# Filling half of the attention slots through DRAM instead of by TensorE, and moving the convolution's products ahead of the score ring

## The chip, the cores and the metric

The kernel runs on eight cores of one Trainium2 chip, which stand on two dies of four. Every core executes the same program on its own slice of the rows. The metric is the device time in microseconds of the slowest core. Each core has TensorE (PE, matrix products), VectorE (DVE), ScalarE (ACT), GpSimd (POOL) and SyncE (SP, which here issues all DMAs). The engines run their own instruction lists in order and meet at semaphores.

## The reference

Two layers over `x` of shape (2, 1024, 128). Layer 0 is a gated causal attention plus two feed-forward paths. Layer 1, which the change concerns, normalises the result and runs two attentions of 16 heads of 8 channels, an expert layer (8 experts, two per row, weighted by gates) and a 3-tap depthwise convolution ahead of one of the attentions. In outline:

```python
x3 = layernorm(x1)                      # rows after layer 0
# first attention (16 heads of 8), feeds the experts
q, k, v = x3 @ Wq, x3 @ Wk, x3 @ Wv
ctx = softmax(q @ k.T / sqrt(8)) @ v    # per head, over all 1024 rows
o1 = layernorm(x3 + ctx @ Wo + bo) ...  # then routing and eight experts
# second attention, on convolved rows
y = conv(x3); q2, k2, v2 = split(y @ (qkv + pe @ qkv))
out = x1 + attention(q2, k2, v2) @ ao + experts(o1)
```

## The kernel before

Cores 0 to 3 hold batch 0 and cores 4 to 7 batch 1. Every core computes layer 0 for all 1024 rows of its batch, in two blocks of 512 rows (`BLOCKS`), and layer 1's queries for its own 256 rows (`OWN`) only. The constants `pick(c)` are 1 for the core's own chunk and 0 for the other three.

Order on TensorE. First the feed-forward and attention work of layer 0, as a list of units (`FIRST`, `EARLY`, `BESIDE`, `TAIL`). `TAIL` ends with the second MLP products, `("m2", 0)` and `("m2", 1)` (helper `last`, L816). VectorE adds each to `x_tok` (L470), takes statistics (L379, L382) and normalises (`layer1_norm`, L387) into `stage`. POOL takes the root for block 0 (L1579), ScalarE that for block 1 (L1277). `keys_values` then turns the normalised rows (L795), computes keys, queries and values; the core's own query rows are selected by 8 products with picked identities (`picked_ident`, L986).

Keys and queries of the first attention are needed as float32 products of bf16 matrices. So `split_rest` (L594 to L596) splits each into three bf16 parts, and six pairs of parts (`PRODUCTS`) are stacked on 48 rows: a slot, one for each head, two heads on one 128-row tile. TensorE fills the slots: `fill_slots` (L1015 for keys, L1023 for queries) multiplies 0/1 selection matrices with the parts, and ScalarE copies the result out of PSUM into `kslot[0]` and `qslot[0]` (L1458, L1464). There are 20 fillings (`SLOTS`), three before the ring and 17 in it.

The ring: for every head and query tile TensorE computes scores over all 1024 keys (`peak_scores`, L1089) into one of two pairs of PSUM banks, and VectorE takes their maximum (`find_peak`, L641); 64 peaks in all, 8 for each of eight groups (`ALL_G`; groups 0 to 3 are the first attention, 4 to 7 the second). When a group's 8 peaks are done, POOL splits its maxima in three bf16 parts (`split`, L1637 to L1641), TensorE turns them (L1096), VectorE copies them (L648), and SyncE writes them by two DMAs (L1728) into spare rows of the query slots, so that the group's key scores come out with the maximum taken off. `RING_START` is 8 peaks, the turn of group 0, and 3 peaks (`AHEAD` is 11); `FILLS` says how many fillings follow each of the 12.

The step loop: 64 steps, 8 for each group. In step t TensorE computes the key scores of step t+1 (L1111), one peak or two (in the steps of `TWO_PEAKS`), and the sums over values (L1125); ScalarE takes the exponentials (L1510). `beside` puts further work behind chosen steps: the second attention's keys (`conv_keys`, L1042) behind steps 2 and 3, values (`conv_values`, L1054) behind 4 and 5, queries (`conv_queries`, L1064) behind 6, all through PSUM bank 6 with a copy by ScalarE, and the transposes of the core's rows for the residual (`turn_own`, L1173) behind 9. The convolution itself (`convolve`, VectorE) is done before the ring. SyncE stores its keys and queries to DRAM behind group 1's maxima and loads them into the second slots piece by piece (L1717, L1719).

Of the kernel before, what the change touches and what calls it, by code (L numbers as in the profile page):

```python
# [56 lines left out]
SLOTS = [("k", 0, 0), ("q", 0, 0), ("k", 1, 0), ("k", 0, 1), ("k", 1, 1)]  # L57
for _g in range(1, GROUPS):
    SLOTS += [("k", s, u) for u in (2 * _g, 2 * _g + 1) for s in range(2)] + [("q", 0, _g)]
SLOTS_OF = [3, 10, 15, 20]  # L60
FIRST_PAIRS = 5


AHEAD = 11
FILLS = (1, 1, 1, 1, 1, 1, 1, 4, 1, 2, 1, 2)
# [129 lines left out]
def build(nc, t, out):  # L195
    ctx = ExitStack()
    with ctx:
# [6 lines left out]
        def flat(a):  # L204
# [71 lines left out]
        sel_k, sel_q = (a.bitcast(BF16) for a in (hid0[0][:, 0:PARTS * PAIRS * P // 2], hid0[1][:, 0:PARTS * PAIRS * P // 2]))  # L276
        picked_ident = sb("picked_ident", [P, CHUNKS * P])[:, :]
# [18 lines left out]

        landed = {n: sem("in_" + n) for n in NDMA}
# [15 lines left out]
            "l_var l_rs l_n l_t_psum l_t_kept own_ready lk_ready lq_ready lv_ready k_hi_kept q_hi_kept k_parts_kept own_psum slots_ready slots_kept picked own_t_psum "  # L313
# [7 lines left out]
        b_stored, stored = sem("b_stored"), sem("stored")  # L321
        slots_loaded = [sem(f"slots_loaded{g}") for g in range(GROUPS)]
# [50 lines left out]
        def _(dve):  # L373
# [56 lines left out]
            def unit(kind, n, k=0):  # L430
# [30 lines left out]
                elif kind == "x2":  # L461

                    dve.wait_ge(S["av_kept"], BT * (n + 1))
                    stats(n, xn_of[n], "m_var")
                    link(v.tensor_tensor(x_tok[:, blk(n)], x_tok[:, blk(n)], xn_tok[:, blk(n)], ALU.add))
                    normalise(n, xn_of[n], n1_of[n], "m_rs", n + 1, "m_n")
                elif kind == "m2":

                    dve.wait_ge(S["m2_ready"], n + 1)
                    v.tensor_tensor(x_tok[:, blk(n)], x_tok[:, blk(n)], ps[:, bank, :], ALU.add).then_inc(S["m2_kept"], 1)  # L470
                    dve.wait_ge(S["m2_kept"], n + 1)
                    stats(n, x_of[n], "l_var")
                    if n == 0:
                        layer1_norm(0)

            def layer1_norm(s):
# [3 lines left out]
                else:  # L480
                    first_norm(s, x_of[s], lambda j: stage[:, s, tile(j)], 5, "l_n")
# [137 lines left out]
            split_rest(0, 0, "q_hi_kept", ps[:, 0, OWN:2 * OWN], q_parts, slice(0, OWN), "q_parts_kept")  # L619
            split_rest(1, 1, "k_hi_kept", ps[:, 1, :], k_parts, blk(1), "k_parts_kept")  # L620
            convolve(1)
            def add_bias():

                dve.wait_ge(S["own_t_psum"], 1)
                v.tensor_tensor(tiled(xb_own), tiled(ps[:, 6, 0:OWN]), rep("bo", OT), ALU.add).then_inc(S["xb_ready"], 1)
# [98 lines left out]
            def expert_bias():  # L724
# [5 lines left out]
            beside = {9: (add_bias,),  # L730
                      36: (lambda: heads_out(0),), 45: (expert_norm,), 47: (expert_normed,), 49: (keep_out1,),
# [58 lines left out]
        def _(pe):  # L790
# [21 lines left out]
            def last(bank, src, weights, ready):  # L812

                for j in range(BT):
                    for fc in range(FC):
                        ins = mm(ps[:, bank, tile(j)], src[:, fc * BLK + j * P:fc * BLK + (j + 1) * P],  # L816
                                 weights[:, fc * D:(fc + 1) * D], start=fc == 0, stop=fc == FC - 1)
                ins.then_inc(S[ready], 1)

            def unit(kind, n, k=0):  # L820
# [62 lines left out]
                elif kind == "m2":  # L883
                    pe.wait_ge(S["m1_done"], FC * (n + 1))
                    last(bank, mlp_h[n], w0[:, W0["m2"]:W0["m2"] + HID], "m2_ready")
# [82 lines left out]

            def keys_values(s):

                pe.wait_ge(landed["w1"], 16)
                pe.wait_ge(S["l_n"], s + 1)
                if s:
                    pe.wait_ge(S["m2_kept"], BLOCKS)
                if s == 0:
                    turn(0, lambda j: stage[:, 0, tile(j)]).then_inc(S["l_t_psum"], 1)
# [3 lines left out]
                else:  # L980

                    pe.wait_ge(S["picked"], CHUNKS)
                    for i in range(OT):
                        for c in range(CHUNKS):
                            n = OT * c + i
                            ins = mm(ps[:, 0, tile(i)], stage[:, n // BT, tile(n % BT)], picked_ident[:, tile(c)],  # L986
                                     start=c == 0, stop=c == CHUNKS - 1)
                    ins.then_inc(S["own_psum"], 1)
                    turn(7, lambda j: stage[:, 1, tile(j)]).then_inc(S["l_t_psum"], 1)
                    pe.wait_ge(S["own_ready"], 1)  # L990
                    mm(ps[:, 0, OWN:2 * OWN], wcol("q"), x3_own, start=True, stop=True).then_inc(S["lq_ready"], 1)
                    pe.wait_ge(S["l_t_kept"], 2)
                    pe.wait_ge(S["k_parts_kept"], 1)
# [9 lines left out]
            def fill_slots(first, end):  # L1003

                for i in range(first, end):
# [4 lines left out]
                    if kind == "k":  # L1010
                        pe.wait_ge(landed["sel_k"], 16)
                        pe.wait_ge(S["k_parts_kept"], s + 1)
                        for part in range(PARTS):
                            at = (part * PAIRS + u) * P
                            ins = mm(ps[:, bank, :], sel_k[:, at:at + P], k_parts[:, part, blk(s)], start=part == 0,  # L1015
                                     stop=part == PARTS - 1)
                    else:
                        pe.wait_ge(landed["sel_q"], 16)
                        pe.wait_ge(S["q_parts_kept"], 1)
                        for m in range(2):  # L1020
                            for part in range(PARTS):
                                at = (part * PAIRS + 2 * u + m) * P
# [4 lines left out]
            for units in TAIL:  # L1027
                for u in units:
                    unit(*u)
# [28 lines left out]
            def conv_queries():  # L1058

                pe.wait_ge(S["bv_kept"], 2)  # L1060
                pe.wait_ge(S["picked"], 2 * CHUNKS)
# [763 lines left out]
```

## Time and profile before

| | |
|---|---|
| median of 3 runs | 316.78 us (316.49 to 317.01) |
| profiled execution | 316.8 us |
| span of its slowest core | 315.0 us |
| spans of its cores | 312.8 to 315.0 us |
| busy over the span | PE 92%, DVE 61%, ACT 63%, POOL 16% |
| chain that ended last | PE 71%, DVE 13%, ACT 9%, waiting for nothing shown 3%, DMA 2% |

The span runs from the first to the last instruction of a core. The chain is followed back from the last instruction to what released it. A line number is one of the kernel before. Times in a timeline are microseconds from the span's start, so `159.47 0.79 PE` is an instruction, or a merged run of them, that starts at 159.47 and takes 0.79 us; what stands in square brackets at the end is how long the engine had been idle, and for whom.

### The profile page before, as it was taken

The page shows a single profiled execution, that of the slowest core. Times are in us where ns is not written, and L with a number is a line of the kernel's source. Part 1 is how long each engine was busy: PE and PEld are TensorE (multiplying, and loading weights), DVE is VectorE, ACT ScalarE, POOL GpSimd, SP SyncE. Part 2 cuts the span into 40 slices and gives each one's busy share as a digit, 9 for nine tenths or more (in the row PEclk, how much of TensorE's full clock was granted, in tenths as well). Part 3 has the DMA queues.
Part 4 walks back from the last instruction along what each step waited for, and adds up shares of the span by engine and source line. Part 5 has one row for each costly group of instructions (what it writes and reads, how often), then busy time and mean ns, then how long its engine had stood idle before and what let it go on. Part 6 is the DMA issues. An engine that isn't in the chain of part 4 may idle for free.

```text
span 315.0 us, 4777 instructions; the slowest of 8 cores (312.8 to 315.0 us)
## 1 busy us (share of the span) xinstructions
PE 289.0 (92%) x1754; PEld 163.9 (52%) x1768; DVE 193.0 (61%) x358; ACT 198.4 (63%) x366; POOL 50.1 (16%) x87
## 2 busy tenths in 40 slices
PE   7999989968999997998889799999999898989993
PEld 2555534535554555866534345543434444448993
DVE  4868994996407110445977485688888994514214
ACT  2579866754634727344467766667778889885452
POOL 0092050030005004210422610101101102000000
PEclk9999999999999999999979999999999999999998
DMA  6985010000003000062000081100100000000000
GB/s 138 321 274 128 2 62 37 0 2 0 0 0 102 0 0 1 2 205 63 1 1 0 1 256 49 19 11 4 22 5 2 2 1 3 0 2 0 3 0 17
DMA packets 11367, 13.67 MB, mean 43 GB/s; under 512 B 5192, under 2 KB 8272, under 8 KB 10960
## 3 DMA queue, kind: packets, MB, share of 16 engines
q1 hardware_dynamic: 11344, 13.37, 15.0%
q8 instruction: 14, 0.23, 0.3%
q14 instruction: 9, 0.07, 0.1%
HBM read 12.86 MB, written 0.46 MB: 42 GB/s over the span
## 4 chain that ended last, share of the span: by engine, by line
PE 71%; DVE 13%; ACT 9%; issue 3%; DMA 2%; SPq 0%; ACTq 0%; DVEq 0%
PE ps L809 14%; PE ps L1089 7%; PE ps L1111 6%; PE ps L1125 6%; ACT qk L1510 6%; PE ps L1194 5%; PE ps L816 5%; PE ps L1244 4%; PE ps L802 4%; PE ps L1015 3%; DVE neg_m L641 3%; PE ps L945 2%; PE ps L881 2%; PE ps L923 2%; DMA cst<-in_consts 2%
## 5 line engine op out<-in xcount | busy, mean ns | idle before, releaser
L641 DVE TENSOR_REDUCE neg_m<-ps 128x1 f32<-128x1024 f32 x64 | 75.9, 1221 | 19.6 <-PE ps L1089 19.4
L1510 ACT ACTIVATE qk<-ps 128x512 f32<-128x512 f32 (+1 forms) x128 | 73.1, 600 | 17.5 <-PE ps L1111 17.0
L809 PE MATMUL ps<-we,wf 128*128 128x512 f32 x128 | 57.6, 595 | 1.2 <-ACT we L1304 1.2
L809 PEld LDWEIGHTS ps<-we,wf 128*128 128x128 f32 x128 | 23.3, 190 | 26.6 <-issue 25.8
L1270 ACT ACT_TABLE_LOAD x23 | 29.5, 1283 | 1.1 <-PEq L1818 0.7
L1111 PE MATMUL ps<-qslot,kslot 128*128 128x256 bf16 x128 | 24.4, 275 | 1.3 <-issue 1.3
L1111 PE MATMUL ps<-qk,kslot 128*128 128x256 bf16 x128 | 23.0, 275 | 0.4
L1111 PEld LDWEIGHTS ps<-qslot,kslot 128*128 128x128 bf16 x128 | 10.2, 97 | 20.4 <-ACT qk L1510 8.4
L1125 PE MATMUL ps<-qk,wf 128*32 128x256 f32 x256 | 20.5, 391 | 0.0
L1546 ACT ACTIVATE qk<-ps,cols 128x256 f32<-128x256 f32 x32 | 12.9, 474 | 11.7 <-PE ps L1194 11.7
L1089 PE MATMUL ps<-kslot,qk 128*128 128x512 bf16 x58 | 17.8, 380 | 1.7 <-DVE neg_m L641 1.1
L1089 PE MATMUL ps<-kslot,qslot 128*128 128x512 bf16 x57 | 18.0, 392 | 1.4 <-ACT kslot L1458 0.9
L802 PE MATMUL ps<-big,wf 128*128 128x512 f32 x32 | 15.3, 604 | 2.6 <-issue 2.6
L1194 PE MATMUL ps<-stage_t,we 128*128 128x256 f32 x64 | 16.4, 389 | 0.0
L554 DVE TENSOR_REDUCE nm<-ps 128x1 f32<-128x128 f32 (+7 forms) x8 | 6.1, 759 | 16.6 <-PE ps L925 16.5
L765 DVE SCALAR_TENSOR_TENSOR stage<-ps,gates,stage 128x128 f32<-128x128 f32 x14 | 4.3, 347 | 19.0 <-PE ps L1244 19.0
L1244 PEld LDWEIGHTS ps<-we,qk 128*128 128x128 f32 x128 | 15.3, 192 | 0.3
L1244 PE MATMUL ps<-we,qk 128*128 128x128 f32 x128 | 15.4, 275 | 0.0
L1015 PE MATMUL ps<-big,we 128*128 128x512 bf16 x47 | 13.8, 408 | 1.5 <-DVE big L596 1.0
L1111 PEld LDWEIGHTS ps<-qk,kslot 128*128 128x128 bf16 x128 | 9.7, 98 | 10.6 <-ACT qk L1510 5.1
L1637 POOL CAST m_split<-neg_m 128x8 bf16<-128x8 f32 x8 | 1.5, 191 | 85.3 <-DVE neg_m L641 85.3
L1458 ACT ACTIVATE kslot<-ps,cst 128x512 bf16<-128x512 f32 x16 | 11.0, 688 | 5.4 <-PE ps L1015 5.2
(235 smaller groups left out, 457.8 us busy)
## 6 DMA issues: line engine op xcount, KB each, us to landing
we<-in_L_ffn_We SPq DMA_DIRECT2D x2, 1024.0 KB, 7.2
wf<-in_wf SPq DMA_DIRECT2D x1, 1280.0 KB, 17.6
rot<-in_rot SPq DMA_DIRECT2D x1, 1024.0 KB, 12.8
wf<-in_wf SPq DMA_DIRECT2D x1, 1024.0 KB, 15.5
w<-in_w SPq DMA_DIRECT2D x1, 960.0 KB, 10.1
we<-in_sel_k SPq DMA_DIRECT2D x1, 768.0 KB, 5.3
we<-in_sel_q SPq DMA_DIRECT2D x1, 768.0 KB, 5.1
w<-in_w SPq DMA_DIRECT2D x1, 580.0 KB, 12.3
```

The costliest lines, as they stand in the source:

```text
L641: v.tensor_reduce(neg_m[:, g % 2, at:at + 1], pair, AX.X, ALU.max, negate=True).then_inc(S["ring_free"], 1)
L802: ins = mm(ps[:, b, :], wf[:, WF[w] + fc * P:WF[w] + (fc + 1) * P], xn_t[:, blk(n)], start=True, stop=True)
L809: ins = mm(ps[:, bank, :], wf[:, at:at + P], src[:, blk(fc)], start=fc == 0, stop=fc == FC - 1)
L816: ins = mm(ps[:, bank, tile(j)], src[:, fc * BLK + j * P:fc * BLK + (j + 1) * P], weights[:, fc * D:(fc + 1) * D], start=fc == 0, stop=fc ...
L1015: ins = mm(ps[:, bank, :], sel_k[:, at:at + P], k_parts[:, part, blk(s)], start=part == 0, stop=part == PARTS - 1)
L1089: ins = mm(ps[:, bank + f, :], qslot[a][:, own_slot(h), tile(qt)], kslot[a][:, h // 2, blk(f)], start=True, stop=True)
L1111: ins = mm(ps[:, score_bank(n), pair * OWN:(pair + 1) * OWN], kslot[a][:, h // 2, tile(s)], qslot[a][:, own_slot(h), :], start=True, stop= ...
L1125: ins = mm(ps[VW * i:VW * (i + 1), 7, 0:OWN], va[a][:, s, GH * (g % GROUPS) + i, :], probs_of(a, step, (i % 2) * 2 * OWN + (i // 2) * OWN, ...
L1194: ins = mm(ps[:, 2 * (e % 2) + half, m * OWN:(m + 1) * OWN], we1[:, at:at + P], o1_t, start=True, stop=True)
L1244: ins = mm(ps[:, bank, tile(j)], qk[:, e % 2, fc * OWN + j * P:fc * OWN + (j + 1) * P], we2[:, at:at + D], start=fc == 0, stop=fc == FC - 1)
L1270: nc.scalar.add_instruction(mybir.InstLoadActFuncSet(name=nc.get_next_instruction_name(), act_func_set_id=TABLES[name], ins=[], outs=[]))
L1510: fn(probs_of(a, step, par * 2 * OWN, 2 * OWN), ps[:, score_bank(n), :], ACT.Exp, scale=HEAD_SCALE[a]).then_inc(S["probs_done"], 1)
```

## The change

- Slots of heads 8 to 15 (groups 2 and 3) are no longer filled by TensorE. SyncE stores the parts of these 64 channels to DRAM in slot order (18 DMAs: keys of block 0, queries, keys of block 1) and loads whole slots back (4 DMAs). The first peak of group 2 waits for them. `SLOTS` keeps 10 entries, and the selection matrices are half as wide.
- The convolution's keys, values and queries are computed in the ring's start (`CONV_AT`), not behind steps 2 to 6, on TensorE and ScalarE.
- The core's query rows are no longer selected and copied first: `own_wq` holds four copies of the query weights, each times `pick(c)`, and four products add up. The core's rows for the residual are selected by POOL (`own_rows`, now called twice), so `turn_own` and `add_bias` go.
- The MLP product of block 1 reports each of its four row tiles, in two PSUM banks in turn, and VectorE adds and takes statistics tile by tile (`last_rows`). The transposes of block 0 stand ahead of it, and those of block 1 follow tile by tile (`normed_turned`).
- POOL sets `kslot[0]`'s upper half to ones at the start, the second values (`va[1]`) right behind the root of the second block, and the second query slots behind the maxima of group 1.

```diff
-SLOTS_OF = [3, 10, 15, 20]
+SLOTS = [("k", 0, 0), ("q", 0, 0), ("k", 1, 0), ("k", 0, 1), ("k", 1, 1),
+         ("q", 0, 1), ("k", 0, 2), ("k", 1, 2), ("k", 0, 3), ("k", 1, 3)]
+SLOTS_OF = [3, 10]
+FILLED = PAIRS // 2
-FILLS = (1, 1, 1, 1, 1, 1, 1, 4, 1, 2, 1, 2)
+FILLS = (1, 1, 0, 1, 1, 1, 1, 1, 0, 0, 0, 0)
+CONV_AT = {2: ("keys", 0), 7: ("keys", 1), 9: ("values", 0), 10: ("values", 1), 11: ("queries", 0)}
...
+            def last_rows(bank):
+                for j in range(BT):
+                    row = x_of[1](j)
+                    dve.wait_ge(S["m2_ready"], 2 + j)
+                    v.tensor_tensor(row, row, ps[:, 3 if j % 2 else bank, tile(j)], ALU.add).then_inc(S["m2_kept"], 1)
+                    dve.wait_ge(S["m2_kept"], 2 + j)
+                    link(v.bn_stats(st[:, 1, j, :], row))
+                    ins = v.bn_aggr(mv[:, 1, j, :], st[:, 1, j, :])
+                ins.then_inc(S["l_var"], 1)
...
+            def normed_turned(s):
+                for j in range(BT):
+                    pe.wait_ge(S["l_n"], s + 1 + (j if s else 0))
+                    ins = nc.tensor.transpose(ps[:, (0, 7)[s], tile(j)], stage[:, s, tile(j)], ident)
+                ins.then_inc(S["l_t_psum"], 1)
...
-                    pe.wait_ge(S["picked"], CHUNKS)
-                    for i in range(OT):
-                        for c in range(CHUNKS):
-                            n = OT * c + i
-                            ins = mm(ps[:, 0, tile(i)], stage[:, n // BT, tile(n % BT)], picked_ident[:, tile(c)],
-                                     start=c == 0, stop=c == CHUNKS - 1)
-                    ins.then_inc(S["own_psum"], 1)
-                    turn(7, lambda j: stage[:, 1, tile(j)]).then_inc(S["l_t_psum"], 1)
-                    pe.wait_ge(S["own_ready"], 1)
-                    mm(ps[:, 0, OWN:2 * OWN], wcol("q"), x3_own, start=True, stop=True).then_inc(S["lq_ready"], 1)
+                    for c in range(CHUNKS):
+                        ins = mm(ps[:, 0, OWN:2 * OWN], own_wq[:, tile(c)], x3_t[:, c * OWN:(c + 1) * OWN], start=c == 0,
+                                 stop=c == CHUNKS - 1)
+                    ins.then_inc(S["lq_ready"], 1)
...
-            for units in TAIL:
-                for u in units:
-                    unit(*u)
+            for u in [*TAIL[0], *TAIL[1]]:
+                unit(*u)
+            normed_turned(0)
+            for u in TAIL[2]:
+                unit(*u)
...
+                    elif g < len(SLOTS_OF):
+                        pe.wait_ge(S["slots_kept"], SLOTS_OF[g])
                     else:
-                        pe.wait_ge(S["slots_kept"], SLOTS_OF[g])
+                        pe.wait_ge(p_loaded, 16 * 4)
...
             inverse_root(1, "m_var", 2, EPS0, "m_rs")
+            pool.wait_ge(S["av_ready"], KT)
+            g.memset(va[1], 1.0).then_inc(S["values_set"], 1)
             inverse_root(0, "l_var", 1, EPS0, "l_rs")
-            pool.wait_ge(S["av_ready"], KT)
-            pool.wait_ge(S["conv_scaled"], 1)
-            g.memset(va[1], 1.0).then_inc(S["values_set"], 1)
-            pool.wait_ge(S["m2_ready"], BLOCKS)
-            pool.wait_ge(S["conv_scaled"], 2)
-            g.memset(words(qslot[1]), 0.0).then_inc(S["slots_set"], 1)
...
+            def store_parts(dram, side, parts, ready, n, at):
+                sp.wait_ge(S[ready], n)
+                by_product = dram.rearrange("(h m j) t -> m h j t", h=HEADS // 2, j=HD)
+                for m, pair in enumerate(PRODUCTS):
+                    sp.dma_start(by_product[m][:, :, at], parts[P // 2:P, pair[side], at]).then_inc(p_stored, 16)
+            def load_parts():
+                sp.wait_ge(S["slots_set"], 3)
+                sp.wait_ge(p_stored, 16 * 3 * N_PRODUCTS)
+                by_parity = lambda dram: dram.rearrange("(u p r) t -> p r u t", u=PAIRS - FILLED, p=2)
+                for par in range(2):
+                    rows = slice(64 * par, 64 * par + MROW)
+                    sp.dma_start(kslot[0][rows, FILLED:PAIRS, :], by_parity(kp_dram)[par]).then_inc(p_loaded, 16)
+                    sp.dma_start(qslot[0][rows, par * PAIRS + FILLED:(par + 1) * PAIRS, :], by_parity(qp_dram)[par]
+                                 ).then_inc(p_loaded, 16)
+            store_parts(kp_dram, 1, k_parts, "k_parts_kept", 1, blk(0))
+            store_parts(qp_dram, 0, q_parts, "q_parts_kept", 1, slice(0, OWN))
+            store_parts(kp_dram, 1, k_parts, "k_parts_kept", 2, blk(1))
+            load_parts()
             for g in range(ALL_G):
                 sp.wait_ge(S["ring_free"], RING_AT["turn", g] + 1)
```

## Rows read from the trace of the kernel before

**Rows 1.** Cores: span and mean granted TensorE clock.

```profile
core 0: 312.9 us, clock 1.000
...
core 2: 315.0 us, clock 0.992
```

**Rows 2.** Windows of core 0: busy time by engine, granted clock, DMA.

```profile
160.00:165.00 5.00, 5.00 (x25) 2.27 (x24) 5.00 (x5) 3.80 (x6) 0.00 (x0) 1.00 0.00 0
...
178.00:200.00 22.00, 22.00 (x216) 11.11 (x215) 14.70 (x14) 13.85 (x26) 0.97 (x5) 1.00 0.40 112
```

**Rows 3.** The same windows of core 2, ahead of the ring and at its start.

```profile
155.00:160.00 5.00, 2.50 (x15) 1.12 (x14) 4.45 (x8) 2.71 (x6) 2.06 (x2) 0.97 0.01 2
160.00:165.00 5.00, 5.00 (x17) 1.96 (x16) 3.50 (x3) 2.90 (x4) 0.00 (x0) 0.68 0.00 0
```

**Rows 4.** Timeline of TensorE on core 2: start, us, instruction, count, idle before.

```profile
141.89 3.81 PE L816 MATMUL ps<-w,qk 128*128 128x128 f32 x32 [0.87 <-ACT qk L1318]
...
159.47 0.79 PE L1089 MATMUL ps<-kslot,qslot 128*128 128x512 bf16 x2 [0.87 <-ACT kslot L1458]
```

**Rows 5.** Timeline of TensorE on core 0, the ring's start.

```profile
159.11 0.59 PE L1089 MATMUL ps<-kslot,qslot 128*128 128x512 bf16 x2 [0.87 <-ACT kslot L1458]
...
170.47 0.23 PE L1096 MATMUL ps<-ident_b,m_split 128*24 128x128 bf16 x1
...
177.71 0.60 PE L1111 MATMUL ps<-qslot,kslot 128*128 128x256 bf16 x4 [1.33 <-issue]
```

**Rows 6.** Pieces of the chain of waits, core 2: start, us, what.

```profile
163.91 0.65 PE ps L1015 x3
...
201.42 0.57 PE ps L1125 x8
202.96 0.57 PE ps L1125 x8
```

**Rows 7.** Timeline of TensorE on core 2, steps 2 to 6.

```profile
185.89 1.12 PE L1042 MATMUL ps<-big,w 128*128 128x512 f32 x2
...
191.33 1.15 PE L1054 MATMUL ps<-w,big 128*64 128x64 f32 x32
...
196.58 1.99 PE L1064 MATMUL ps<-big,rot 128*128 128x256 f32 x8
```

**Rows 8.** Timeline of VectorE on core 2, 141 to 155 us.

```profile
141.26 1.11 DVE L387 TENSOR_SCALAR stage<-big,mv,rs 128x128 f32<-128x128 f32 x4 [1.56 <-POOL rs L1579]
145.73 0.69 DVE L470 TENSOR_TENSOR big<-big,ps 128x512 f32<-128x512 f32 x1 [3.36 <-PE ps L816]
...
148.32 1.11 DVE L387 TENSOR_SCALAR stage<-big,mv,rs 128x128 f32<-128x128 f32 x4
...
152.44 0.75 DVE L607 SCALAR_TENSOR_TENSOR big<-big,cols 128x511 f32<-128x511 f32 x1
...
153.72 1.68 DVE L595 CAST big<-stage 128x256 bf16<-128x256 f32 x1
```

**Rows 9.** One line by itself: durations in ns, shortest, median, longest.

```profile
L595 DVE CAST big<-stage x3: 427/428/1684, 150.1 to 156.5; 128x512 bf16<-128x512 f32 x2, 128x256 bf16<-128x256 f32 x1
```

**Rows 10.** Timeline of VectorE on core 0, group 0's peaks.

```profile
159.74 9.14 DVE L641 TENSOR_REDUCE neg_m<-ps 128x1 f32<-128x1024 f32 x8 [0.48 <-PE ps L1089]
```

**Rows 11.** Timeline of POOL on core 2.

```profile
130.03 1.04 POOL L1579 TENSOR_TENSOR rs<-sd,half 128x4 f32<-128x4 f32 x1
...
151.74 3.51 POOL L1612 MEMSET big<- 128x4096 bf16 x1 [10.60 <-DVE big L603]
```

**Rows 12.** Timeline of SyncE on core 2: DMA issues.

```profile
173.03 1.66 SPq L1728 DMA_DIRECT2D qslot<-m_t  x2
...
222.56 0.32 SPq L1719 DMA_DIRECT2D kslot<-kb_dram  x1
```

**Rows 13.** DMA issues by size, us from issue to landing.

```profile
we<-in_L_ffn_We SPq DMA_DIRECT2D x2, 1024.0 KB, 7.2
...
kb_dram<-big SPq DMA_DIRECT2D x1, 256.0 KB, 2.1
```

More of the change, by code:

```diff
@@ L810, in hidden, with last @@
                 ins.then_inc(S[ready], 1)
-            def last(bank, src, weights, ready):
+            def last(bank, src, weights, ready, other=None):
                 for j in range(BT):
+                    if other and j >= 2:
+                        pe.wait_ge(S["m2_kept"], j)
                     for fc in range(FC):
-                        ins = mm(ps[:, bank, tile(j)], src[:, fc * BLK + j * P:fc * BLK + (j + 1) * P],
+                        ins = mm(ps[:, other if other and j % 2 else bank, tile(j)], src[:, fc * BLK + j * P:fc * BLK + (j + 1) * P],
                                  weights[:, fc * D:(fc + 1) * D], start=fc == 0, stop=fc == FC - 1)
-                ins.then_inc(S[ready], 1)
+                    if other or j == BT - 1:
+                        ins.then_inc(S[ready], 1)
             def unit(kind, n, k=0):
@@ L1209, in _ @@
                 filled += FILLS[i]
+                if i in CONV_AT:
+                    kind, half = CONV_AT[i]
+                    if kind == "keys":
+                        conv_keys(half)
+                    elif kind == "values":
+                        conv_values(half)
+                    else:
+                        conv_queries()
             pe.wait_ge(S["lv_kept"], 2)
@@ L1499, in conv_queries @@
                 fn(q_b, ps[:, 6, 0:OWN], ACT.Copy).then_inc(S["bq_kept"], 1)
+            filled = FIRST_SLOTS
+            for i in range(len(RING_START)):
+                fill_slots(filled, filled + FILLS[i])
+                filled += FILLS[i]
+                if i in CONV_AT:
+                    kind, part = CONV_AT[i]
+                    if kind == "keys":
+                        conv_keys(part)
+                    elif kind == "values":
+                        conv_values(part)
+                    else:
+                        conv_queries()
             def exps(g, s):
@@ L1604, in _ @@
                     S["picked"], 1)
+            for c in range(CHUNKS):
+                g.tensor_scalar(own_wq[:, tile(c)], wcol("q"), pick(c), None, ALU.mult).then_inc(S["picked"], 1)
             pool.wait_ge(S["h2_ready"], BLOCKS * FC)
@@ L1779, in selections @@
 def selections(side):
[L1782 removed]
+    ones = np.zeros((P, PARTS, FILLED, P), np.uint16)
     for m, parts in enumerate(PRODUCTS):
[L1784 removed]
+        for head in range(2 * FILLED):
             u, par = divmod(head, 2)
```

104 lines of the change are left out of this document (52 added, 52 removed).

## The prediction

> **What bounds the kernel now.** I read the cores first [rows 1]: core 2 needs 315.0 us, core 0 only 312.9. The profiled run took 316.8, its slowest core's span and 1.8 us around it; the median shown is 316.78, so the sum starts from 316.8. Next the windows of both cores: between 160 and 165 us core 0 has the full TensorE clock and runs 25 matmuls [rows 2]; core 2 has 0.68 on average, most of the stretch at the lower level, 1.2 GHz, and runs 17 [rows 3]. That fall is what core 2 has more, 2.1 us, and it sets the reported time. Ahead of it TensorE had little to do: it stood for ScalarE's fillings, the last time 0.87 us before the first peak at 159.47 [rows 4].
>
> The chain of waits and the timelines then show three stretches. First, from the end of the MLP's last matmuls (start 141.89, 3.81 long [rows 4]) to the first peak (159.47, called R) the chain runs along VectorE, which works without a stop from 148.32 on. Second, the ring's start, from R to the first key scores (X), is 177.71-159.11=18.6 us on core 0 [rows 5]: 11 peaks, 17 fillings, a turn, and at its end 1.33 us in which TensorE waits for ScalarE's last filling. Third, in the step loop TensorE is busy 22.00 of 22.00 us [rows 2] at 1.54 us a step with one peak [rows 6]. What it issues there shows in full.
>
> **Stretch one.** The transposes of block 0's normalised rows move ahead of the last MLP matmuls. These started at 141.89 [rows 4]; the transposes need the normalisation that ends at 141.26+1.11=142.37 [rows 8] and take some 0.5 themselves, so the matmuls start at 142.9, 1.0 late, and end at 146.7. In return the sum and the statistics go tile by tile beside them. From addition (145.73) to normalisation (148.32) VectorE needed 2.59 us [rows 8], 2.0 of it addition and statistics of four tiles; one tile is an estimated 0.75, so 1.25 come back. I take 0.1 as the balance. TensorE's new query product (eight matmuls of the form that takes 1.99 [rows 7], in place of the selection and one product) stays beside VectorE, which has the first keys' remainder and the first convolution until about 153.2.
>
> Then VectorE's cast of the queries' remainder: 1.68 us, while the same line takes 0.43 for twice the columns [rows 9]. It lasts until POOL's memset of the second values (151.74 to 155.25 [rows 8, 11]) ends. That memset moves to about 131.1, behind POOL's root [rows 11]; the one for the second queries goes behind the second maxima. The cast becomes about 0.28, 1.4 less, and all that follows hangs on it: the keys' remainder, the third filling, the first peak. The Trainium skill (GPSIMD Engine Reference, section 1, Specifications) says that POOL shares its SBUF interfaces with VectorE's instructions in a 2-port mode and with those of two SBUF inputs; by it the cast waits too, and its 1.68 agrees; the instruction of two SBUF inputs at 152.44 [rows 8], which by the page would be held as well, ran in 0.75 in the midst of the memset, and there the measurement decides. Together R comes 1.5 us earlier, at 158.0 on core 2.
>
> **Stretch two.** Of the ring's 17 fillings 7 are left; the convolution's products come in, which take 1.12 twice, 1.15 twice and 1.99 [rows 7], in starts 1.05, 1.05, 1.08, 1.08 and 1.92 or 6.2 us. Up to group 0's last peak TensorE then has 6 fillings of 0.65 [rows 6], 8 peaks of 0.43 (two matmuls where a filling has three) and one key product: 8.4 us. VectorE's eight peaks take 9.14 [rows 10] and stay the bound, so the turn stays at R+11.4 [rows 5]. Behind it: turn and three peaks 1.5, values 2.2, queries 1.9, and 0.4 twice for waiting, since all convolution products use one bank that ScalarE must empty: 6.3. X is at R+17.7 instead of R+18.6: 0.9 less. X is then near 175.7. If TensorE waits for nothing there it is 1.7 less, if each of the three empties costs 1.0 it is 1.3 more.
>
> **Stretch three.** The five products leave steps 2 to 6 and the two transposes of the core's rows leave step 9: 6.2 [rows 7] and an estimated 0.25, 6.45 us of an engine that never rests. Two things take some back. With seven peaks in steps 0 to 3 VectorE needs 7 times 1.14 [rows 10], 8.0 us, for TensorE's 7.5 or so: 0.2 are lost (0 to 0.5). And group 1's maxima: turn in step 4 at about X+9, copy, SyncE's two issues (1.66 [rows 12]), landing about 2.1 behind an issue, as the small store does [rows 13]: X+13.3, for key scores due at X+12.8. The products had covered that. I take 0.5 (0 to 1.5). Net 5.75 less.
>
> **The path through DRAM.** 18 stores of 64 or 32 KB and 4 loads of 98 to 393 KB (983 KB each way) enter SyncE's queue ahead of group 0's maxima and of the 2 MB of expert weights. Sources are ready at 151.1, 154.4 and 156.1. Such an issue costs between 0.32 and 0.83 us [rows 12]. At 0.32 the stores are out at 158.0, landed at 160.1, the loads issued at 161.4 and landed after at most 7.2 (what 1024 KB took beside another such transfer [rows 13]), 168.6: hidden. At 0.83 for each they run from 151.1 to 166.0, landed 168.1, loads issued 171.4, landed 178.6, the maxima behind them: key scores 3 us late. I take the low end, as the convolution's pieces, whose form is like the stores', cost that [rows 12]. Group 2's peaks need the loads at step 3, 181.5, later than either. POOL's selections of the core's rows lie between two splits each, where POOL is idle; ScalarE's first keeping waits for one at step 8, long after. The extra memset comes at the start, in place of the four products that made the picked identities. Both cost nothing; should a selection reach into the next split, its maxima come late by so much.
>
> **Sum.** 316.8 - 1.5 - 0.9 - 5.75 = 308.65, with the clock as it was. Now the clock: from 155 to 160 us TensorE was busy 2.50 of 5 us [rows 3], and then the clock fell. Now the query filling no longer waits for the cast, and of the 2.5 us of standing about 1.3 are left ahead of R. Core 0 kept its clock even before [rows 1, 2]. I take it that none falls: 2.1 less, **306.5**.
>
> **The rivals.**
> - *The clock still falls* on at least one core before or within the ring, where waits for the turn and the shared bank are left. For it: core 2 fell, and half of the gap ahead of the fall is still there. Then 308.6.
> - *POOL's memset in its new place blocks VectorE.* At 131.1 it starts with the normalisation (131.17) for which TensorE has 1.2 us of other work. For it: the 1.68 us cast. Against it: a product with a pointer scalar ran beside the old memset at 152.44 without being held [rows 8]. If it is held until 134.6, TensorE loses 2.4: 308.9.
> - *The maxima wait behind the DRAM transfers*, 3 us as above: 309.6.
> - *VectorE bounds the first ten steps.* 14 peaks at 1.14 are 16.0 us for TensorE's 17; if every double step waits, 1.5 more: 308.0.
> - *Slower than before.* The 22 transfers run one behind the other on SyncE's queue instead of overlapping. At 2.1 each [rows 13] the last lands at 151.1+46=197, group 0's maxima at 200, and key scores start 24 us late: 330. It decides from 1.45 us per transfer on, when the maxima land 10.3 us late. Against it: a piece of the second attention takes SyncE 0.32 us to issue [rows 12], not 2. The Trainium skill (DMA: Bandwidth & Descriptors, Anatomy of one DMA) says that each DMA carries about 2 us whatever its size; by that rule, and without overlap, 22 small ones would be 44 us, much the same time. The 2.1 of the small store agrees with it as to one transfer; whether 22 overlap no row says.
>
> **Chances.** Forecast 0.50, clock falls 0.24, memset 0.06, DRAM wait 0.10, VectorE 0.06, serial 0.03, something else slower 0.01. The low end is no stall in the loop (0.7) and the matmuls' late start made good or a quicker ring start (1.3): 304.5. The high end is the clock's fall with a wait of 2.4 behind it: 311.0. Within 0.2%, about what can be told from no change here, would need 10 us of losses exactly: 0.01. Faster 0.95, slower 0.04.
>
> **What would show it.** Right: granted clock 1.00 on all cores between 155 and 170; the 256-column cast at 0.3; the first peak near 158.0, the first key scores near 175.7; steps 2 to 6 at 1.54 or 1.97 us; no wait before group 2's first peak. Wrong: TensorE standing before the first key scores for SyncE's transfer, a gap at step 7 above 1.5 us, the normalisation at 131.2 stretched to 134.6, or VectorE without pause through steps 0 to 9.

## The result, and the profile after

The changed kernel takes 326.8 us, the median of five executions (326.22 to 339.34); the kernel before took 316.89 beside it. The ratio is 1.030, with a 95% interval of 1.028 to 1.033: slower, where 306.5 and faster was forecast.

The first view is that of the cores. Its rows answer to [rows 1]. They are spans, and the execution took 1.8 us more than its longest, so the 306.5 forecast stands for a span of 304.7. Four cores need 306.5 to 308.3 us, 1.8 to 3.6 more than that, and the other four 324.

```profile
core 0: 324.4 us, clock 0.907
core 1: 324.2 us, clock 0.908
core 2: 306.7 us, clock 0.996
...
core 4: 324.4 us, clock 0.907
...
core 6: 306.5 us, clock 1.000
```

Both kinds of core stand on each die, and neighbours (0 and 1, 2 and 3, and so on) fare alike. In every one of the five executions at least two such pairs were slow, not always the same ones; once four cores were at 0.86 to 0.89 and took up to 337.6.

Windows of core 0 (busy by engine, then the granted clock) show when its clock went down and when it came back:

```profile
135.00:140.00 5.00, 4.70 (x38) 4.43 (x39) 1.84 (x4) 0.78 (x1) 0.00 (x0) 0.98 0.77 219
140.00:145.00 5.00, 4.34 (x12) 1.82 (x12) 2.65 (x13) 3.33 (x5) 1.27 (x2) 0.81 0.68 201
...
295.00:299.00 4.00, 4.00 (x24) 3.68 (x24) 2.96 (x4) 1.68 (x4) 0.00 (x0) 0.81 0.00 0
299.00:301.00 2.00, 2.00 (x13) 1.84 (x13) 0.61 (x2) 0.34 (x1) 0.00 (x0) 0.97 0.00 0
```

From 140 to 299 us it is 0.81, which is neither 1.00 nor the lower level of [rows 3]. A whole core's mean of 0.907 is what 159 us at 0.81 give; only one execution of each kernel has a trace, so in the others a pair "at 0.81" is one with a mean near 0.91. In that stretch an engine bound by nothing but this clock would lose 0.19 of 159, 30 us; core 0 lost 324.4-306.5=17.9 against core 6. In the step loop a step with one peak takes 203.38-201.56=1.82 us on core 0, 0.28 more than the 1.54 of full speed and less than the 0.36 that 0.81 alone would add. TensorE was busy for 151.53 of the 159 us; why the steps lose less than the clock does is not shown.

```profile
201.56 0.73 PE L1150 MATMUL ps<-qk,wf 128*32 128x256 f32 x8
...
203.38 0.74 PE L1150 MATMUL ps<-qk,wf 128*32 128x256 f32 x8
```

What happened just ahead of the fall is the same on all eight cores, those that kept their clock included. The timelines of POOL, VectorE and TensorE on core 0:

```profile
130.00 1.04 POOL L1612 TENSOR_TENSOR rs<-sd,half 128x4 f32<-128x4 f32 x1
130.99 3.51 POOL L1645 MEMSET big<- 128x4096 bf16 x1
```

```profile
131.14 4.01 DVE L393 TENSOR_SCALAR stage<-big,mv,rs 128x128 f32<-128x128 f32 x4 [1.32 <-POOL rs L1612]
...
143.17 1.11 DVE L393 TENSOR_SCALAR stage<-big,mv,rs 128x128 f32<-128x128 f32 x4 [1.56 <-POOL rs L1612]
```

```profile
129.81 3.73 PE L836 MATMUL ps<-wf,we 128*128 128x128 f32 x32
135.30 0.63 PE L813 MATMUL ps<-cst,stage 128*128 128x128 f32 x4 [1.75 <-DVE stage L393]
135.76 3.74 PE L836 MATMUL ps<-w,qk 128*128 128x128 f32 x32
139.33 4.34 PE L902 MATMUL ps<-stage_t,w 128*128 128x512 f32 x8
```

The second values' memset starts behind the root, 0.15 us ahead of the normalisation. The same four instructions take 4.01 us under it and 1.11 for the other block. TensorE, which needs the normalised rows, stands 1.75 us, restarts at 135.30, and within 5 us the clock of two pairs is down.

On a core that kept its clock, the forecast's stretches can be read. TensorE and VectorE of core 6, against [rows 4 to 6] and [rows 8 to 10]:

```profile
144.25 3.74 PE L836 MATMUL ps<-w,qk 128*128 128x128 f32 x32
...
159.18 0.59 PE L1115 MATMUL ps<-kslot,qslot 128*128 128x512 bf16 x2 [0.87 <-ACT kslot L1484]
...
170.39 0.23 PE L1122 MATMUL ps<-ident_b,m_split 128*24 128x128 bf16 x1 [1.35 <-POOL m_split L1675]
...
176.73 0.60 PE L1137 MATMUL ps<-qslot,kslot 128*128 128x256 bf16 x4
...
180.75 0.64 PE L1150 MATMUL ps<-qk,wf 128*32 128x256 f32 x8
...
182.29 0.64 PE L1150 MATMUL ps<-qk,wf 128*32 128x256 f32 x8
```

```profile
154.81 0.29 DVE L618 CAST big<-stage 128x256 bf16<-128x256 f32 x1
...
159.81 9.20 DVE L660 TENSOR_REDUCE neg_m<-ps 128x1 f32<-128x1024 f32 x8 [0.48 <-PE ps L1115]
```

The cast is down from 1.68 to 0.29, the first key scores come 176.73-159.18=17.55 us behind the first peak, and a step with one peak is 182.29-180.75=1.54. SyncE's queue on the same core, against [rows 12]: 18 stores, four loads, then group 0's maxima.

```profile
152.37 3.80 SPq L1769 DMA_DIRECT2D kp_dram<-big  x6
...
159.89 3.63 SPq L1769 DMA_DIRECT2D kp_dram<-big  x6
165.28 0.36 SPq L1778 DMA_DIRECT2D kslot<-kp_dram  x1
...
166.66 0.44 SPq L1779 DMA_DIRECT2D qslot<-qp_dram  x1
170.90 1.59 SPq L1791 DMA_DIRECT2D qslot<-m_t  x2
```

The queue is free at 167.1 and waits until 170.9 for the maxima: the path through DRAM delays nothing, and in the step loop TensorE never waits for a load.

### The profile page after: what moved, and what is told of

The parts are those of the page before. It is cut to its first block, busy times and chain, and to the rows that moved or that the text cites. A ratio compares the mean times of both kernels' runs of the same rounds, so it can differ in the third digit from the quotient of the medians.

```text
span 324.4 us, 4703 instructions; the slowest of 8 cores (306.5 to 324.4 us)
## 1 busy us (share of the span) xinstructions
PE 302.8 (93%) x1720; PEld 167.4 (52%) x1720; DVE 196.7 (61%) x360; ACT 191.2 (59%) x353; POOL 57.7 (18%) x96
## 4 chain that ended last, share of the span: by engine, by line
PE 77%; DVE 11%; ACT 6%; issue 2%; DMA 2%; POOL 1%; SPq 0%; ACTq 0%; DVEq 0%; POOLq 0%
PE ps L827 14%; PE ps L1115 10%; PE ps L1137 10%; PE ps L1150 8%; PE ps L1212 5%; PE ps L1270 4%; PE ps L836 4%; PE ps L820 3%; ACT qk L1544 3%; PE ps L968 2%; PE ps L946 2%; DMA cst<-in_consts 2%; PE ps L872 2%; DVE stage L393 2%; PE ps L1037 1%
## 5 line engine op out<-in xcount | busy, mean ns | idle before, releaser
L660 DVE TENSOR_REDUCE neg_m<-ps 128x1 f32<-128x1024 f32 x64 | 77.3, 1223 | 23.3 <-PE ps L1115 22.8
L1137 PE MATMUL ps<-qslot,kslot 128*128 128x256 bf16 x128 | 27.6, 306 | 0.0
L1137 PE MATMUL ps<-qk,kslot 128*128 128x256 bf16 x128 | 25.5, 305 | 0.2
L1150 PE MATMUL ps<-qk,wf 128*32 128x256 f32 x256 | 23.6, 445 | 0.0
L1115 PE MATMUL ps<-kslot,qslot 128*128 128x512 bf16 x64 | 22.2, 437 | 1.1 <-ACT kslot L1484 1.1
L1115 PE MATMUL ps<-kslot,qk 128*128 128x512 bf16 x64 | 22.4, 437 | 0.3 <-DVE neg_m L660 0.3
L1212 PE MATMUL ps<-stage_t,we 128*128 128x256 f32 x64 | 17.7, 412 | 0.0
L1137 PEld LDWEIGHTS ps<-qk,kslot 128*128 128x128 bf16 x128 | 10.5, 104 | 12.3 <-issue 5.3
L1212 PEld LDWEIGHTS ps<-stage_t,we 128*128 128x128 f32 x64 | 11.9, 201 | 2.4 <-issue 0.5
L1434 ACT ACTIVATE qk<-ps,nm 128x128 f32<-128x128 f32 (+7 forms) x8 | 5.9, 741 | 10.1 <-DVE nm L577 10.0
```

The costliest lines, as they stand in the source:

```text
L660: v.tensor_reduce(neg_m[:, g % 2, at:at + 1], pair, AX.X, ALU.max, negate=True).then_inc(S["ring_free"], 1)
L1115: ins = mm(ps[:, bank + f, :], qslot[a][:, own_slot(h), tile(qt)], kslot[a][:, h // 2, blk(f)], start=True, stop=True)
L1137: ins = mm(ps[:, score_bank(n), pair * OWN:(pair + 1) * OWN], kslot[a][:, h // 2, tile(s)], qslot[a][:, own_slot(h), :], start=True, stop= ...
L1150: ins = mm(ps[VW * i:VW * (i + 1), 7, 0:OWN], va[a][:, s, GH * (g % GROUPS) + i, :], probs_of(a, step, (i % 2) * 2 * OWN + (i // 2) * OWN, ...
L1212: ins = mm(ps[:, 2 * (e % 2) + half, m * OWN:(m + 1) * OWN], we1[:, at:at + P], o1_t, start=True, stop=True)
```

## The experiments

**The memset's place.** Two runs. The first puts the memset of the changed kernel back where the kernel before has it; the second gives the kernel before the early memset and nothing else.

```diff
 (changed kernel, "late")
             inverse_root(1, "m_var", 2, EPS0, "m_rs")
+            inverse_root(0, "l_var", 1, EPS0, "l_rs")
             pool.wait_ge(S["av_ready"], KT)
+            pool.wait_ge(S["conv_scaled"], 1)
             g.memset(va[1], 1.0).then_inc(S["values_set"], 1)
-            inverse_root(0, "l_var", 1, EPS0, "l_rs")
```

> The changed kernel with one thing undone: POOL's memset of the second values goes back behind the first convolution product. On the cores that keep the full clock, TensorE no longer stands 1.4 to 1.75 us ahead of the block-1 transposes (1.9 us less to the peaks), but the 256-column cast is held again (1.4 us more): spans of about 306 to 308 us. Theory 'memset or stand' (the early memset, by itself or by the stand it causes, is what brings the clock to 0.81 at 139 us): granted clock 0.99 or more on all cores, time 307.5 to 310. Rival 'dense schedule' (the tighter schedule as a whole brings it down, whatever POOL does): clock about 0.91 on at least one pair of cores, time 323 to 327.

> The kernel before with one thing of the change: POOL's memset of the second values at 131 us. Theory 'memset or stand': the normalisation is stretched from 1.1 to 4.0 us, TensorE stands 1.75 us, and 4 us later the clock falls to 0.81 on some pairs: time 332 to 338, mean clock about 0.91. Rival 'dense schedule': full clock, and only the stand less the cast's gain: 316.8 + 1.9 - 1.4 = 317.3.

Late: 311.91 us (310.79 to 312.37, four executions), ratio 0.984 (0.981 to 0.988), no core at 0.81. The cast is held again, and the short fall to 1.2 GHz ahead of the ring is back on some cores (mean clock 0.987). Early, in the kernel before: 334.87 us (334.58 to 334.98), pairs at 0.907 in six of six, while the cores that kept their clock need 313.3 to 314.5. VectorE's and TensorE's rows on core 2 of that run are those of the changed kernel:

```profile
131.22 4.01 DVE L387 TENSOR_SCALAR stage<-big,mv,rs 128x128 f32<-128x128 f32 x4 [1.32 <-POOL rs L1579]
```

```profile
135.38 0.63 PE L795 MATMUL ps<-cst,stage 128*128 128x128 f32 x4 [1.75 <-DVE stage L387]
```

So this one move costs 18 us with none of the rest of the change beside it.

**The memset or the stand.** Three runs take them apart: the memset with no stand, in the changed kernel and in the one before (it waits for the normalisation and then runs beside dense matmuls), and a stand with no memset, by pairs of small GpSimd operations ahead of the root (three pairs: TensorE stands 3.00 us; two: 1.65).

```diff
 (memset behind the normalisation)
+            pool.wait_ge(S["m_n"], 2)
             pool.wait_ge(S["av_ready"], KT)
             g.memset(va[1], 1.0).then_inc(S["values_set"], 1)
 (kernel before, stand only)
+            pool.wait_ge(S["m_var"], 2)
+            for _ in range(2):   # 3 in the first run
+                link(g.tensor_tensor(nrm[:, 1, 0:BT], half[:, 0:BT], half[:, 0:BT], ALU.add))
+                link(g.tensor_tensor(nrm[:, 1, BT:2 * BT], one_col[:, 0:1].to_broadcast([P, BT]), half[:, 0:BT], ALU.pow))
             inverse_root(1, "m_var", 2, EPS0, "m_rs")
```

> The changed kernel with POOL's memset of the second values still ahead of the MLP's end, but behind block 1's normalisation, so that it runs beside the same dense matmuls and holds nothing up. Tells the stand from the memset. 'Stand' (the standing and the restart of all cores together trips the clock): full clock, normalisation 1.1 us, spans near 304.6 us, time 306 to 308. 'Memset beside matmuls' trips it: clock about 0.91, time 322 to 325. 'Dense schedule': the same as the last, 322 to 325.

> The kernel before with six small extra POOL instructions on 4 columns ahead of the root of block 1, which delay it some 3 us so that TensorE stands about 2 us ahead of the block-1 transposes; no memset there. 'Stand': clock about 0.91, time 333 to 338. 'Memset beside matmuls' and 'dense schedule': full clock, 316.8 + 2 = 318.8.

> The kernel before with four small extra POOL instructions on 4 columns ahead of block 1's root: TensorE stands about 1.7 us ahead of the block-1 transposes, as in the changed kernel, but no memset runs there. 'Stand': the clock falls to 0.81 in nearly all executions, mean clock near 0.91, time 333 to 336. 'Memset beside matmuls' or 'memset and stand together': full clock, 318 to 319.

> The kernel before with the memset of the second values moved to 132.4 us, behind block 1's normalisation: it runs beside the same dense matmuls and holds nothing up. 'Stand': full clock, 316.8 - 1.4 for the cast that is no longer held = 315.4. 'Memset beside matmuls': mean clock near 0.91 on some pairs in most executions, 332 to 334.

The changed kernel with the memset behind the normalisation: 307.57 us, one execution of four at 325.25 with cores 0 and 1 at 0.907. The kernel before with it: 314.29 (314.17 to 314.52), six executions, none with a fall, ratio 0.993 (0.991 to 0.995); in place of a loss the quick cast and a full clock ahead of the ring are worth 2.5 us together. POOL and TensorE there, on core 5:

```profile
132.78 3.51 POOL L1611 MEMSET big<- 128x4096 bf16 x1 [1.28 <-DVE stage L387]
```

```profile
133.84 0.60 PE L795 MATMUL ps<-cst,stage 128*128 128x128 f32 x4
```

The stand of 1.65 us with no memset: 336.09 (335.45 to 355.02), pairs at 0.81 in seven of seven. The stand of 3.00: two executions at 321.1 and 321.8 with no 0.81, and two at 362 with four to six cores down. Its trace, of the execution at 321.1, shows one more thing: on core 5 the clock is at 0.50 from 138 to 140 us, and the first product behind the stand takes 5.37 us for 3.74.

```profile
136.53 5.37 PE L816 MATMUL ps<-w,qk 128*128 128x128 f32 x32
```

So behind the long stand a core can restart at the lower level, and that run says less about 0.81 than the shorter stand does. The memset is thus only the cause of the stand, and it is the stand that brings the fall on, given what else goes on there.

**How long a stand, and what runs beside it.** One pair of GpSimd operations in place of two; and the stand of 1.65 us with the 2 MB of expert weights, which in the kernel before are issued at 133.6 us and move their data from about 135 to 144, held back until the second MLP products of both blocks are done (issued at 148.18).

```diff
             sp.wait_ge(S["y_ready"], BLOCKS)
+            sp.wait_ge(S["m2_ready"], BLOCKS)
             load_first_layers(half)
             load_second_layers(0)
```

> The kernel before with one pair of small GpSimd operations ahead of block 1's root, so that TensorE stands some 0.5 us on every core before the transposes of the normalised tokens, a third of the stand that brought the granted clock to 0.81 in seven of seven executions. If any stand at this place does it, pairs of cores show 0.81 again in most executions and the time is 334 to 338 us. If the length of the stand matters, no core shows 0.81 and the time is the kernel's own plus the stand, 317.3 us. I expect the second, at 0.6.

> The kernel before with the same stand of 1.7 us (two pairs of small GpSimd operations), but the loads of the expert weights, 2 MB that land from 133 to 142 us beside the restarting matmuls, are issued only when both blocks' gated MLP inputs are done. Theory, the stand and the restart of TensorE on all cores together are enough: pairs of cores at 0.81 in nearly all executions, 334 to 338 us. Rival, the transfer beside the restart is needed: no core at 0.81 and 318.5 us, the kernel's own time plus the stand. I expect the first, at 0.8.

The single pair made TensorE stand only 0.28 us in place of the 0.5 expected; 317.34 us (316.08 to 319.88), ten executions, no 0.81. The second run went against the expectation, which had given 0.8 to a fall: 318.73 us (317.42 to 319.19), ten executions, and no core at 0.81 in any. That is the kernel's own time, 316.75, plus the stand and 0.3. Its windows (core 6) beside those of the run with the transfer (core 0), DMA rate at the end:

```profile
135.00:140.00 5.00, 4.23 (x37) 4.26 (x38) 1.92 (x5) 0.78 (x1) 0.00 (x0) 1.00 0.00 0
140.00:145.00 5.00, 4.13 (x14) 1.90 (x14) 3.06 (x13) 3.60 (x5) 1.27 (x2) 1.00 0.00 0
```

```profile
135.00:140.00 5.00, 5.00 (x39) 4.52 (x40) 1.80 (x4) 0.78 (x1) 0.00 (x0) 1.00 0.97 330
140.00:145.00 5.00, 4.13 (x15) 2.07 (x14) 2.30 (x12) 4.04 (x5) 1.27 (x2) 0.83 0.28 77
```

But the two had run on different chips. So both were tried on one chip: the stand with its transfer once more, and the changed kernel itself, early memset, stand and all, with its weights behind the second MLP products too (issued at 149.15). In both edits it is these products that are waited for, not the gated inputs that the expectations name.

```diff
 (changed kernel)
             sp.wait_ge(S["y_ready"], BLOCKS)
+            sp.wait_ge(S["m2_ready"], 1 + BT)
             load_first_layers(half)
```

> The kernel before with the stand of 1.7 us and its transfers where they were, once more, on the chip of the other kernel of this pair: in an earlier set seven of seven executions had pairs of cores at a granted clock of 0.81, on another chip than the one on which the kernel without the transfer had none in ten. If it was the transfer that made the difference: 0.81 again in most executions here, 334 to 338 us or more. If it was the chip: 318.5 us and no 0.81.

> The changed kernel as it is, with its early memset and the stand of 1.75 us, and the 2 MB of expert weights issued only when the last gated MLP input of block 0 is done, so that they land behind 147 us instead of from 133 to 142 us. If stand and transfer are needed together: no core at 0.81, and the time is that of the forecast's memset rival, 307.8 plus the stand of 1.75, 309 to 310 us. If the stand is enough: 326 to 327 us, as the changed kernel. If the late weights run into the stores and loads of the slots, half a microsecond to two more: 310 to 312 us.

The control: 335.14 us (334.63 to 335.91), pairs at 0.81 in seven of seven. The changed kernel with the weights later: 309.94 (309.67 to 310.67), ratio 0.979 (0.977 to 0.980), four executions, all cores at 0.995 or more. Its normalisation is held and its TensorE stands just as before, as core 5's timelines and window show:

```profile
131.63 4.01 DVE L393 TENSOR_SCALAR stage<-big,mv,rs 128x128 f32<-128x128 f32 x4 [1.31 <-POOL rs L1612]
```

```profile
135.79 0.63 PE L813 MATMUL ps<-cst,stage 128*128 128x128 f32 x4 [1.75 <-DVE stage L393]
```

```profile
140.00:145.00 5.00, 3.60 (x10) 1.33 (x10) 3.05 (x13) 3.58 (x5) 1.27 (x2) 1.00 0.00 0
```

One wait on SyncE's queue gives back 17 us: the fall that comes every time needs the stand and the transfer beside the restart together.

**The rest of the change.** With the memset in two halves in two gaps of POOL ahead of the root, neither cast nor normalisation is held. From that version, all twenty slots by TensorE (no DRAM); and the convolution's products back behind steps 2 to 6.

```diff
+            g.memset(va[1][:, 0:BT], 1.0)
             pool.wait_ge(S["av_ready"], KT)
+            g.memset(va[1][:, BT:KT], 1.0).then_inc(S["values_set"], 1)
             inverse_root(1, "m_var", 2, EPS0, "m_rs")
-            g.memset(va[1], 1.0).then_inc(S["values_set"], 1)
```

> The changed kernel with the memset of the second values cut in two and put in gaps of POOL ahead of block 1's root, at about 123 and 127 us, so that nothing waits for it, neither the normalisation nor the later cast. Theory 'stand' (a stand of TensorE of 1.75 us on all cores, followed by dense matmuls, is what lets the clock fall to 0.81): full clock, spans near 305 us, time 307.3, and few or no executions with a pair of cores at 0.91. Rival 'memset beside matmuls': falls as often as in the changed kernel, 323 to 325. If the denser schedule alone lets it fall now and then, about one execution in four is near 325, as in the experiment with the memset behind the normalisation.

> As the last, but all 20 slots are filled by TensorE again and nothing goes through DRAM; the convolution's products stay ahead of the step loop. Prices the path through DRAM alone: ten fillings of 0.65 us of TensorE and the wait for the last of them, 6.5 to 8 us: time 314 to 315.5. If the transfers had cost something that no row shows, the difference would be smaller than 6.5.

> The changed kernel with the memset in two gaps (307.8 us), and the convolution products of block 0's keys, values and queries back behind the ring's steps 2 to 6, where the kernel before has them. Theory of the prediction: the move ahead of the ring gains only what VectorE's and ScalarE's parallel work gains, so undoing it costs 0 to 1 us: 307.8 to 308.8 us. Rival, the steps with products hid waits of the ring's start, so the move itself cost something: 306.5 to 307.5 us. Rival, the move carries much of the gain: over 310 us.

Two halves: 307.82 us (307.65 to 308.0), ratio 0.972 (0.970 to 0.975). On core 0 the first peak is at 157.94 and the first key scores at 175.50:

```profile
157.94 0.59 PE L1115 MATMUL ps<-kslot,qslot 128*128 128x512 bf16 x2 [0.87 <-ACT kslot L1484]
...
175.50 0.60 PE L1137 MATMUL ps<-qslot,kslot 128*128 128x256 bf16 x4
```

All slots by TensorE: 312.28 (312.07 to 312.57), so the path through DRAM is worth 4.5 us. Ten fillings of 0.65 are 6.5; on core 6 of that run the ring's start lasts 181.00-158.70=22.3 us in place of 17.6, 4.7 longer. The difference is waits of TensorE that fillings now take up: the 1.35 ahead of the turn and the 0.22 twice at the shared bank are gone there:

```profile
158.70 0.59 PE L1114 MATMUL ps<-kslot,qslot 128*128 128x512 bf16 x2 [0.87 <-ACT kslot L1483]
...
181.00 0.60 PE L1136 MATMUL ps<-qslot,kslot 128*128 128x256 bf16 x4
```

Products back in the steps: 312.69 (312.32 to 328.18, the longest with one pair at 0.90), 4.9 us more, against the 0 to 1 I had expected. Two things are in it. The products take 6.2 in the steps but only about 2.5 ahead of the ring: on core 0 the start is 173.81-158.68=15.1 us without them and 17.6 with them. And on seven of the eight cores the clock drops to 1.2 GHz for a while, where TensorE had been busy for little more than half of the time, as core 0's windows show:

```profile
165.00:170.00 5.00, 2.58 (x13) 0.91 (x12) 3.45 (x4) 2.06 (x3) 1.09 (x6) 1.00 0.85 143
170.00:175.00 5.00, 2.89 (x12) 1.13 (x12) 3.70 (x4) 0.57 (x2) 4.54 (x6) 0.73 0.79 132
175.00:180.00 5.00, 5.00 (x24) 1.95 (x22) 2.78 (x3) 2.40 (x6) 1.94 (x3) 0.58 1.01 310
```

Core 6 kept its clock, though it was busy as little (2.40 and 2.92). From its first peak to its end it needs 307.6-157.39=150.2 us, against 305.7-158.31=147.4 with the products ahead: 2.8 for the move alone, and the rest for the clock.

**A version that beats both.** From the two halves, block 0's turns between the tiles of the last MLP product in place of ahead of it.

```diff
 (ahead of the product)
-            normed_turned(0)
 (in it, behind its second tile)
+                    if other and j == 1:
+                        normed_turned(0)
```

> The changed kernel with the memset in two gaps (307.8 us), and the transposes of block 0's normalised tokens placed between the tiles of the last MLP product instead of ahead of it, so that TensorE has 0.9 us of products while VectorE normalises. The wait of 1.4 us ahead of those transposes should go: 306.6 to 307.1 us. If VectorE then only delivers the later tiles late, 307.8 us, the same. If the granted clock falls on a pair of cores in some execution, that one is near 325 us.

307.30 us (307.19 to 307.46), ratio 0.971 (0.968 to 0.973), 0.5 less than without it, and no core fell. The two ran on different chips and their ratios' intervals overlap, but the traces agree: from the turns of block 1 at 134.41 to the first peak at 158.28 core 0 needs 23.87 us, and without the edit 157.94-133.52=24.42. The turns wait for nothing now; part of the 1.4 us comes back as waits behind VectorE. Core 0:

```profile
142.84 2.02 PE L836 MATMUL ps<-w,qk 128*128 128x128 f32 x16 [0.82 <-ACT qk L1343]
144.70 0.60 PE L998 MATMUL ps<-cst,stage 128*128 128x128 f32 x4
```

## Why the prediction was wrong

**The step that failed** is the memset's new place. The forecast let it move "to about 131.1, behind POOL's root" and charged nothing for it. The rival that did charge for it got a chance of 0.06, and its mechanism came true as written: the normalisation held to 135.15, where 134.6 was given, and TensorE late by 1.75 us. The 2.4 that the rival gave had left out the other work it had just named: held until 134.6, the rows come 1.2 us behind the 133.41 at which their transposes start before. The argument against it was the row at 152.44 [rows 8], "a product with a pointer scalar" that ran unhindered beside the old memset. That instruction has two SBUF inputs and the normalisation has one, like the cast that had been held beside it. The row nearest in form was the cast; the two runs with the memset alone moved show both held under it (the normalisation 4.01 against 1.11, the cast 1.71 against 0.29).

**The price of it was missed altogether.** No rival said what a stand on all cores can do to the clock. The forecast weighed only the lower level of [rows 3] ahead of the ring. What took 17 us was a third value, 0.81, on pairs of cores; none of the terms and none of the ends of the range held it. The Trainium skill (TensorE: Matmul & The Clock Gate, Part 1, on the peak-current limiter) states such a level: 13/16 of 2.4 GHz for a whole die once a third core of it runs dense matmuls. The 0.81 agrees. That it takes a whole die does not, for in these runs it went by pairs, from one pair to all four, and all eight cores ran dense matmuls without it before. I had left the rule out because [rows 1] showed 0.99 and more in just such work; it should have been a rival with a price.

**The clock ahead of the ring** was read the right way, but its term of 2.1 was too large. With the cast held (memset late) cores fall to 1.2 GHz, mean 0.987; with it at 0.29 none does in the eight executions of the version with two halves and of the last one, and 2.5 us come back in the kernel before, where the sum had 1.4 for the cast and 2.1 for the clock. The 2.1 compared the slowest core with core 0. But in the seven executions of the kernel before in which every core kept a mean of 0.995 or more, the time was 315.42 to 315.77, as the slowest undisturbed core is one of 313.6 to 314.0 us: only 1.2 less than 316.8.

**The other terms**, on cores that kept their clock, core 0 of the version with two halves against core 0 before. The cores do not reach the same stage at the same time: the turns of block 1 start at 132.97 to 133.41 before and at 132.93 to 134.34 in the version, on core 0 at 133.06 and 133.52. So the first peak is counted from there.

```profile
133.06 0.60 PE L795 MATMUL ps<-cst,stage 128*128 128x128 f32 x4
...
141.53 3.81 PE L816 MATMUL ps<-w,qk 128*128 128x128 f32 x32 [0.87 <-ACT qk L1318]
```

```profile
133.52 0.60 PE L813 MATMUL ps<-cst,stage 128*128 128x128 f32 x4
...
143.03 3.74 PE L836 MATMUL ps<-w,qk 128*128 128x128 f32 x32
```

The last MLP product starts 9.51 behind them for 8.47, 1.0 late as forecast. The first peak comes after 24.42 for 26.05, 1.6 earlier for the 1.5 given. Ring start 18.60 to 17.56, 1.0 less for 0.9; the turn 11.2 behind the first peak for 11.4, and waits for the shared bank of 0.22 twice for 0.4 twice. The rest 135.2 to 129.8, 5.4 less for 5.75. Together 8.1 of 8.15. With 1.2 for the clock this gives 307.5, and the version takes 307.82: what separates it from 306.5 is the clock's term.

**The path through DRAM** was hidden as forecast, but its price was off. A store's issue took 3.80/6=0.63 us, not 0.32, so the loads were all issued by 167.1 and not by 161.4; with 3.8 us of slack ahead of the maxima it cost nothing. The serial rival is out: the last store is issued by 163.5, and the first load, which waits for all of them to land, at 165.28. That agrees with some 2 us for one transfer and shows that 18 overlap. The 2 us that the serial rival cites from the Trainium skill (DMA: Bandwidth & Descriptors, Anatomy of one DMA) are given there for DMAs that GpSimd issues, and these are SyncE's; the rival rests on its row [rows 13].

What stays open: why a transfer beside the restart matters, which no trace shows; what the executions with means below 0.9 went through (up to 362 us, none of them traced); and why the fall also comes rarely with no stand at that place (one of four executions with the memset behind the normalisation, one of six with the products in the steps, two of 53 of the kernel before, at 349.8 and 354.5, both on one chip). The stand of 3.00 us had its transfer and fell in two of four only; its restart at the lower level may be the reason, which is not shown.

## What to carry to other kernels

Before an operation is moved beside another engine's, compare with the instruction of the same form and number of SBUF inputs that already ran beside it, not with one that merely reads similar operands. Before spans of two traces are subtracted, look for a common start, as the cores of one run can lie more than a microsecond apart here. And a fall on one core is priced against the slowest undisturbed core, not against the quickest. A stand is priced by its own length only as long as the clock holds: where it comes on all cores at once, with a large transfer landing beside the restart, have a look at the granted clock of every core over several executions. A transfer of 2 MB whose place is free is moved away from such a point with one wait.

## What the hardware showed that I had not expected

There is a third granted clock, 0.81, which comes on pairs of neighbouring cores. On all 14 cores that four traces show at it, it began between 139 and 141 us and lasted 158 to 161 us (windows of half a microsecond), although the kernels end at 324 and at 333. TensorE was busy without a break in the changed kernel when it was given back. Core 0 of the run with the stand of 1.65 us and no memset:

```profile
295.00:299.00 4.00, 3.95 (x30) 2.07 (x30) 0.42 (x1) 2.76 (x6) 0.00 (x0) 0.81 0.01 4
301.00:303.00 2.00, 2.00 (x21) 1.05 (x20) 0.08 (x1) 1.99 (x6) 0.00 (x0) 1.00 0.00 0
```

With the stand of 1.65 to 1.75 us and the transfer, it came in 25 of 25 executions, on at least three chips; with the stand and no transfer in none of 14, on two of these. A GpSimd memset of 128x4096 bf16, 3.51 us long, held VectorE's normalisation and cast, which have one SBUF input, until it ended: one normalisation of 128x128 took up to 3.44 us in the changed kernel, where four take 1.11. A product of two SBUF inputs took its usual 0.75 beside it, and a sum of two (128x512, with the memset behind the normalisation) its usual 0.69.
